# Who scales the softmax probabilities of two tiles in a four-layer attention kernel

## The edit

VectorE scales two tiles of the 16 (numbers 1 and 2 counted from 0, t = -15 and -14) itself, right behind their reciprocals. It waits for its own reciprocal by a new semaphore, and TensorE waits for another new one before it turns these tiles. GpSimd leaves these two out, and the counts of its semaphores leave them out as well.

```diff
+DIVIDED = {1, 2}
...
+def divided(t):
+
+    return t < 0 and t + L0_TILES in DIVIDED
+
+
+def nth_scaled(t):
+
+    return nth(t) - nth_divided(t)
+
+
+def nth_divided(t):
+
+    return sum(n <= t + L0_TILES for n in DIVIDED)
...
             def turn_probs(t):
                 job = ("t", t)
                 k = jobs.bank(job)
-                pe.wait_ge(scaled, nth(t))
+                if divided(t):
+                    pe.wait_ge(probs_divided, nth_divided(t))
+                else:
+                    pe.wait_ge(scaled, nth_scaled(t))
...
             def invert(t):
                 H = heads(t)
                 dve.wait_ge(exp_done, nth(t))
+                if divided(t):
+                    dve.reciprocal(recip[:, t % RING, 0:1], total[:, t % RING, 0:1]).then_inc(own_recip_done, 1)
+                    dve.wait_ge(own_recip_done, nth_divided(t))
+                    dve.tensor_scalar(probs[:, t % RING, :], probs[:, t % RING, :], recip[:, t % RING, 0:1], None, ALU.mult).then_inc(probs_divided, 1)
+                    return
                 dve.reciprocal(recip[:, t % RING, 0:H], total[:, t % RING, 0:H]).then_inc(recip_done, 1)
...
             def normalise(t):
+                if divided(t):
+                    return
                 H = heads(t)
-                pool.wait_ge(recip_done, nth(t))
+                pool.wait_ge(recip_done, nth_scaled(t))
```

More of the change, by code:

```diff
@@ L571, in layers @@
             sem(n) for n in ("scored", "max_done", "exp_done", "recip_done", "scaled", "weighed"))
+        probs_divided, own_recip_done = sem("probs_divided"), sem("own_recip_done")
         o_hi_done, o_kept, pads_cleared = sem("o_hi_done"), sem("o_kept"), sem("pads_cleared")
```

## The computation

```python
Mn = _conv1x1(Wn, bn, _inorm(x_c))
Mm = _conv1x1(Wm, bm, _inorm(x_s))
A = jax.nn.softmax(jnp.einsum('bct,bcs->bts', Mn, Mm), axis=-1)
Ml = _conv1x1(Wl, bl, x_s)
Mo = jnp.einsum('bcs,bts->bct', Ml, A)
return _conv1x1(Wo, bo, Mo) + x_c
```

## Baseline

| | |
|---|---|
| median time | 397.48 us |
| profiled execution's own time | 398.9 us |
| its span, slowest core (core 3) | 397.0 us |
| spans of all cores | 394.8 to 397.0 us |
| TensorE busy | 378.5 us (95%) |
| VectorE busy | 262.4 us (66%) |
| ScalarE busy | 229.9 us (58%) |
| GpSimd busy | 241.1 us (61%) |
| chain that ended last | TensorE 80%, VectorE 6%, GpSimd 6% |
| GpSimd scaling, all layers | 96 instructions, 1079 ns mean |

### One profiled run, no edit

The page is one execution under the profiler, slowest core; times in us unless marked ns, Lnnn a source line. Parts: engine busy times, 40 slices in busy tenths (PEclk is TensorE's granted clock), DMA queues, the critical chain, the costliest instruction groups (busy, mean ns, idle before and its releaser), DMA issues.

```text
span 397.0 us, 9145 instructions; the slowest of 8 cores (394.8 to 397.0 us)
## 1 busy us (share of the span) xinstructions
PE 378.5 (95%) x3172; PEld 318.0 (80%) x3172; DVE 262.4 (66%) x1029; ACT 229.9 (58%) x762; POOL 241.1 (61%) x221
## 2 busy tenths in 40 slices
PE   7799999799998998999999999989999999999996
PEld 6456796588887987798898889877879998888885
DVE  4887638798989788746444645676783699971202
ACT  2687619999888968659526648657674441111100
POOL 2496965889765638878415437787778755950000
PEclk9999988999999999999999999999999999999999
DMA  7814364132501001543301001130411133400002
GB/s 212 245 30 105 109 142 124 55 105 64 152 2 54 2 2 54 157 137 107 107 0 55 2 2 54 54 107 2 82 54 54 54 107 106 140 21 1 0 9 98
DMA packets 9661, 29.51 MB, mean 74 GB/s; under 512 B 1168, under 2 KB 1552, under 8 KB 9616
## 3 DMA queue, kind: packets, MB, share of 16 engines
q1 hardware_dynamic: 9472, 28.91, 25.0%
q10 hardware_dynamic: 144, 0.02, 0.0%
HBM read 27.87 MB, written 1.05 MB: 73 GB/s over the span
## 4 chain that ended last, share of the span: by engine, by line
PE 80%; DVE 6%; POOL 6%; issue 4%; ACT 3%; DVEq 0%; ACTq 0%; POOLq 0%
PE t_mm L72 15%; PE t_mm L74 14%; PE t_mm L73 14%; PE t_mm L856 9%; PE t_sc L846 4%; PE t_o L866 4%; POOL t_probs L1333 3%; PE t_sc L72 3%; PE t_sc L74 3%; PE t_sc L73 3%; PE t_o L900 3%; POOL w_lo L165 3%; ACT t_probs L1033 2%; PE t_mm L780 2%; DVE t_masked L1176 1%
## 5 line engine op out<-in xcount | busy, mean ns | idle before, releaser
L1333 POOL TENSOR_TENSOR t_probs<-t_probs,t_recip 128x512 f32<-128x512 f32 x96 | 103.2, 1079 | 63.0 <-DVE t_recip L1183 62.5
L165 POOL TENSOR_TENSOR w_lo<-stage,w_hi 128x512 fp32r<-128x512 f32 x74 | 100.6, 1379 | 23.9 <-DVE w_hi L158 17.4
L1033 ACT ACTIVATE t_probs<-t_masked,t_neg_max 128x128 f32<-128x128 f32 (+1 forms) x256 | 106.1, 419 | 6.8 <-DVE t_neg_max L1176 4.4
L1176 DVE CUSTOM_DVE_ANT_0 t_masked<-t_sc,mask 128x128 f32<-128x128 f32 (+1 forms) x256 | 67.3, 318 | 7.8 <-issue 7.7
L72 PE MATMUL t_mm<-turned_hi,w_hi 128*128 128x256 f32 x240 | 71.1, 296 | 1.4 <-DVE turned_lo L1122 1.4
L74 PE MATMUL t_mm<-turned_hi,w_lo 128*128 128x256 f32 x240 | 68.1, 284 | 0.0
L73 PE MATMUL t_mm<-turned_lo,w_hi 128*128 128x256 f32 x240 | 68.0, 284 | 0.0
L856 PE MATMUL t_mm<-identity,t_probs 128*128 128x128 f32 x384 | 58.4, 279 | 6.2 <-POOL t_probs L1333 4.9
L856 PEld LDWEIGHTS t_mm<-identity,t_probs 128*128 128x128 f32 x384 | 43.5, 141 | 19.5 <-POOL t_probs L1333 10.4
L1017 ACT ACTIVATE t_probsT<-t_mm 128x512 f32<-128x512 f32 x62 | 36.8, 594 | 33.0 <-PE t_mm L856 32.0
L1033 ACT ACTIVATION_READ_ACCUMULATOR t_probs<-t_masked,t_neg_max 128x1 f32 x256 | 48.8, 191 | 0.0
(11 more groups left out here) (168 smaller groups left out, 785.4 us busy)
## 6 DMA issues: line engine op xcount, KB each, us to landing
stage<-in_weights SPq DMA_DIRECT2D x37, 512.0 KB, 3.7
stage<-in_ctxT SPq DMA_DIRECT2D x4, 512.0 KB, 4.0
t_rows<-in_rows SPq DMA_DIRECT2D x2, 768.0 KB, 5.9
l_c_sb<-in_ctx SPq DMA_DIRECT2D x4, 256.0 KB, 6.6
x_cur<-in_x SPq DMA_DIRECT2D x4, 256.0 KB, 7.0
t_r<-in_ctx SPq DMA_DIRECT2D x2, 512.0 KB, 6.6
out<-t_probsT SPq DMA_DIRECT2D x3, 256.0 KB, 2.1
t_r<-in_rows SPq DMA_DIRECT2D x1, 512.0 KB, 7.7
```

The costliest lines, as they stand in the source:

```text
L165: pool.tensor_tensor(lo, source(self.stage(n)), as_f32(hi), ALU.subtract).then_inc(self.lo_done, 1)
L1033: last = act.activation(probs[:, t % RING, cols], masked[:, t % RING, cols], ACT.Exp, scale=-1.0, bias=neg_max[:, t % RING, n:n + 1], accu ...
L1176: last = dve.tensor_tensor_reduce(out=masked[:, t % RING, cols], in0=sc[t % TOGETHER][:, cols], in1=mask, scale=-1.0, scalar=-MASKED, op0= ...
L1333: pool.tensor_tensor(p, p, recip[:, t % RING, 0:H].unsqueeze(2).to_broadcast([P, H, BANK // H]), ALU.mult).then_inc(scaled, 1)
```

## Expected

The prediction took TensorE, without a break from about 20 us until layer 1, to bound the columns' layer. A gain of 0.25 to 0.4 us isn't kept; net loss 0.7 us: 397.5 + 0.7 = 398.2 us, range 396.9 to 399.6 us.

## Timing with the edit

Run time stayed within half a per cent, up by 0.32%.

The changed kernel takes 398.73 us in the median of 24 runs, the kernel before 398.11 us in the median of 24 beside it. Some executions, among them the profiled one of the changed kernel and most of those in the experiments, run with a lower clock on one or more dies: they stand in these two medians but not in the ratio, which is 1.0032 with a 95% interval of [1.0022, 1.0042]. The change makes the kernel slower by about 0.3%; on 398 us the interval is 0.9 to 1.7 us.

A forecast was written before the change was run, and what follows sets the result against it.

The forecast's parts named there:

- The gain: Columns' layer: second tile ready about 0.5 us earlier, third some 0.25; TensorE gains 0.25 to 0.4 us, not kept.
- The delay on VectorE: VectorE, 18 to 25 us: each scaling with its wait costs about 0.55 us; fourth tile's reciprocal moves from 21.69 to about 22.8.
- The net loss: Fourth tile's transposes, on the chain at 23.30 us, can start only near 24.0 us; TensorE loses 0.7 us net.
- The following tiles: GpSimd's next scaling is late too, but its transposes stand behind eight matmuls of 3.43 us and don't wait.
- To the end: Chain stays on TensorE until layer 1, so most of the 0.7 us reaches the end: 398.2 us.
- The way to 2% slower: VectorE's 1.1 us delay idles TensorE at each batch of columns, costing granted clock in stages behind: about 406 us; chance 0.02.

## Review

### Why the prediction was right in direction, and where it was short

The main cause of the measured outcome (ratio 1.0032) is that VectorE works through one list in order and had no gap to take the two scalings: they delay everything behind them on it by 1.06 us, and TensorE, which sets the time, ends up waiting for that. It is shown from two sides. With the two scalings left out and the rest of the change kept, the last matmul came 374.20 us behind TensorE's first transposes, with them at 375.09 us, before the change at 374.17. And with both scalings on VectorE but 1.0 us of its statistics put into an earlier idle time of 1.09 us, it came at 374.18 us, as before.

*The gain.* The prediction took TensorE to be 0.25 to 0.4 us ahead after the second and third tile, because VectorE scales a tile in half of GpSimd's time; the transposes came 0.59 and 0.28 us earlier. (It named the third tile's maximum as what stands between the two reciprocals; by the order of the list it is the fourth's, and the time is the same.) It also said that this isn't kept. That holds more strongly than it was put: with no scaling of these tiles at all the transposes came 1.12 and 0.99 us earlier, and the last matmul moved by 0.03 us: TensorE then waits for the fourth tile instead, whose reciprocal comes no earlier.

*The delay on VectorE.* The two scalings were to push back all that follows in VectorE's list. 0.55 us for each scaling with its wait was forecast, 1.1 us in all at the fourth tile's reciprocal; it was 0.52 us each and 1.06 us. That GpSimd's scaling of that tile follows the reciprocal and TensorE waits for it was right: it waited 1.07 us there, and the transposes came 0.95 us later than before.

*The net loss.* 0.7 us was forecast; TensorE lost 0.91 us at the first weighing matmul. This is the term that was mis-sized. The prediction subtracted the place of the fourth tile's transposes on the chain of waits, 23.30 us, from their new start, 24.0 us. But before the change they had started at 23.14 us:

```profile
23.14 0.60 PE L856 MATMUL t_mm<-identity,t_probs 128*128 128x128 f32 x4
```

The chain shows these pipelined instructions 0.16 us later than their start. New start less old start would have given 24.0 - 23.14 = 0.86 us, near the measured 0.95 us.

*The following tiles.* The prediction held that GpSimd's next scaling would be late without effect, since its transposes stand behind eight matmuls of 3.43 us. That is so: the fifth tile's transposes start 3.44 us behind the first weighing matmul, before 3.43. But the lateness has a second way to TensorE that it left out: ScalarE takes the sixth tile's exponentials ahead of its copy of the fourth turned tile, and those wait for VectorE's maximum, which comes 1.06 us late as well (6.32 us behind the first transposes in place of 5.26). With 1.0 us of VectorE's statistics moved behind the fourth tile's reciprocal, the fourth tile came on time, but the weighing still started at 8.40 us in place of 7.69, and 0.76 us was lost at the last matmul. (The same move in the old kernel costs 0.28 us there, by a wait of VectorE for ScalarE.) In the changed kernel itself the two ways end close together: ScalarE's copy of the fourth tile ends at 25.52 us, and TensorE loads the first weights for the weighing at 25.59 us.

*To the end.* Most of the loss was expected to reach it, and all did: 0.91 us at the first weighing matmul, 0.92 us at the last, since TensorE is without a break from there through the columns' layer (busy for all of the 35.0 us from 25 to 60 us, before and after). The median span of cores at full clock grew from 395.0 to 396.0 us. The measured ratio puts the loss at 1.27 us with an interval from 0.9 to 1.7; the traces account for 0.9 to 1.0 us, and whether the rest is anything but scatter stays open.

*The way to 2% slower,* a lower clock from new waits, didn't come: core 3 has a mean granted clock of 1.000 after the change. A lower clock did show in another run: with the two extra scalings while GpSimd still scaled all tiles, TensorE stood idle for 1.03 and 1.04 us ahead of two transposes, and on core 1 its granted clock was 0.50, the level of 1.2 GHz, from 23 to 25 us. Those matmuls lay within the wait for the fourth tile: the four cores of that execution with a mean clock of 0.994 to 0.996 had spans of 397.3 to 398.2 us, around the 397.9 us of cores at full clock.

### What to carry to other kernels

Moving an instruction to an engine that does it twice as fast can pay only if that engine has a gap there, and if something waits for the result; here, with the gap made, both kernels ended at 374.18 us. So look at what stands behind it in the same list, and who waits for that, rather than at the tile that gets ready sooner. Follow the lateness by every engine that takes from the list; closing one way (here the fourth tile's scaling) can leave another of nearly the same length (ScalarE's exponentials ahead of its copy). Where an extra piece of work has to go in, an idle time of the same size earlier in the list can absorb what could run there, and a control with the same move in the old kernel tells whether anything was won.

### What was not expected of the hardware

When VectorE scaled a 128x512 float32 tile in SBUF while GpSimd scaled another, VectorE's instruction took 1.37 us in place of 0.49, and its next one started 1.28 us after it in place of 0.40; both times GpSimd's took its usual 1.04 us. The added scalings with GpSimd still at work cost 2.79 us at the last matmul, three times what they cost with those two tiles taken from GpSimd. The Trainium skill, "SBUF — State Buffer", section "Who interferes with whom", states that VectorE in a mode that uses two ports, which a scaling by a scalar can enter, excludes GpSimd: whoever issues first has the shared pair of ports for the whole instruction, and the other stands still. The trace agrees in that one was held: VectorE's ended 0.29 us behind GpSimd's (18.66 + 1.37 against 18.70 + 1.04), as if it had begun its work only then or been held for most of it. It doesn't agree on the order, as far as recorded starts tell it: VectorE's are 0.04 us ahead both times (18.66 against 18.70, 21.05 against 21.09).

Not every VectorE instruction of this size is held. In the kernel before, the normalisation into xn started at 19.61 us, within GpSimd's two scalings from 18.79 to 21.03 us, and took 0.53 us; with GpSimd idle it took 0.54 us. But two casts of weights, 0.74 us together at 23.47 us, took 2.01 us beside GpSimd's scalings, and these 2.40 us:

```profile
23.47 0.74 DVE L158 CAST w_hi<-stage 128x512 fp32r<-128x512 f32 x2
...
38.23 2.01 DVE L158 CAST w_hi<-stage 128x512 fp32r<-128x512 f32 x2
38.74 2.40 POOL L1333 TENSOR_TENSOR t_probs<-t_probs,t_recip 128x512 f32<-128x512 f32 x2
```

VectorE's wait for its own reciprocal costs 0.12 us: the next instruction starts 0.19 us after a reciprocal of one column with the wait, and 0.07 us after it without.
